# Two logit rows of an attention layer made in quarters during the first stage; a ring of nine slots instead of ten

**Profile.** How to read it: one execution, slowest core, us unless ns; L and a number is a source line. 1 busy time by engine, 2 the same in 40 slices (tenths; PEclk the granted TensorE clock), 3 DMA queues, 4 the chain that set the end, 5 groups by cost and what they waited for, 6 DMA issues and landing times.

```text
span 1782.8 us, 16449 instructions
## 1 busy us (share of the span) xinstructions
PE 1650.5 (93%) x5715; PEld 936.3 (53%) x5732; DVE 1312.1 (74%) x1255; ACT 1015.0 (57%) x819; POOL 320.3 (18%) x241
## 2 busy tenths in 40 slices
PE   6979999999897588898888999999999999999998
PEld 4634444444443477787777865444444444444443
DVE  4798877789879999999999913212399999953331
ACT  3588888887999988889878721000244544400000
POOL 1000000000205102120121212000001011057770
PEclk9999999999998799999999999999999999999999
DMA  9788888887664244454443549888500000199993
GB/s 328 249 283 306 274 291 275 288 287 265 206 212 142 94 149 170 148 208 171 172 164 149 178 169 315 282 281 278 189 0 0 12 0 12 31 327 359 366 363 132
DMA packets 158573, 362.11 MB, mean 203 GB/s; under 512 B 8481, under 2 KB 17569, under 8 KB 154289
## 3 DMA queue, kind: packets, MB, share of 16 engines
q1 hardware_dynamic: 112466, 276.86, 44.5%
q10 hardware_dynamic: 40176, 69.74, 11.9%
q0 software_dynamic: 5872, 14.75, 2.5%
HBM read 355.01 MB, written 6.31 MB: 203 GB/s over the span
## 4 chain that ended last, share of the span: by engine, by line
PE 58%; DVE 19%; issue 12%; ACT 9%; DMA 1%; SPq 0%; POOL 0%; DVEq 0%; ACTq 0%; POOLq 0%
PE ps L461 22%; PE ps L435 11%; PE ps L448 10%; DVE work L1256 6%; PE ps L669 4%; DVE adj_ring L1178 3%; DVE adj_ring L1175 3%; ACT adj_ring L850 3%; PE ps L566 3%; DVE work L1260 1%; ACT work L860 1%; ACT work L828 1%; ACT work_small L828 1%; PE ps L493 1%; DVE work L1119 1%
## 5 line engine op out<-in xcount | busy, mean ns | idle before, releaser
L669 PE MATMUL ps<-work 128*128 128x512 f32 x512 | 261.7, 593 | 1.8 <-issue 0.7
L435 PE MATMUL ps<-adj_ring,table_a 128*128 128x512 f32 x512 | 231.3, 598 | 1.9 <-DMA adj_ring<-in_adjT 1.6
L574 PE MATMUL ps<-work,table_a 128*128 128x256 f32 x1024 | 227.9, 382 | 2.6 <-ACT table_a L766 2.6
L461 PE MATMUL ps<-adj_ring,table_a 128*128 128x512 f32 x512 | 221.3, 593 | 0.8 <-ACT table_a L946 0.7
L448 PE MATMUL ps<-work,table_b 128*128 128x512 f32 x432 | 201.3, 614 | 14.6 <-ACT work L808 14.6
L574 PEld LDWEIGHTS ps<-work,table_a 128*128 128x128 f32 x1024 | 193.6, 191 | 28.0 <-ACT table_a L766 2.9
L566 PE MATMUL ps<-ident,adj_ring 128*128 128x128 f32 x1024 | 136.3, 290 | 70.3 <-ACT work L860 41.3
L461 PE MATMUL ps<-adj_ring,table_b 128*128 128x512 f32 x448 | 195.8, 594 | 0.0
L566 PEld LDWEIGHTS ps<-ident,adj_ring 128*128 128x128 f32 x1024 | 121.4, 149 | 94.3 <-ACT work L860 49.3
L1349 POOL TENSOR_TENSOR small<-small,columns 128x4 f32<-128x4 f32 x16 | 57.9, 3620 | 628.8 <-DVE small L1070 628.8
L461 PEld LDWEIGHTS ps<-adj_ring,table_a 128*128 128x128 f32 x512 | 96.8, 190 | 119.9 <-issue 119.8
(11 more groups left out here) (171 smaller groups left out, 2195.2 us busy)
## 6 DMA issues: line engine op xcount, KB each, us to landing
adj_ring<-in_adjT SPq DMA_DIRECT2D x184, 1024.0 KB, 6.8
adj_ring<-in_adjT ACTq DMA_DIRECT2D x64, 1024.0 KB, 5.7
adj_ring<-in_adj SPq DMA_DIRECT2D x32, 2048.0 KB, 7.8
work<-in_adjT SPq DMA_DIRECT2D x8, 1024.0 KB, 9.9
work<-in_inlT SPq DMA_DIRECT2D x8, 512.0 KB, 12.1
x_feat<-in_x SPq DMA_DIRECT2D x4, 512.0 KB, 9.6
f_bc<-f_row SPq DMA_DIRECT2D x1, 2048.0 KB
table_plain<-h_stage POOLq DMA_DIRECT2D x8, 256.0 KB, 6.0
```

The lines of the kernel that those rows point to most:

```text
L435: mm = nc.tensor.matmul(bank(0), Ga[:, CT * c + k, :], A[:, n % STREAMS, k * BW:(k + 1) * BW], start=False, stop=c == NC - 1 and k == CT - 1)
L461: mm = nc.tensor.matmul(acc(b), G[:, CT * c + k, :], src(c, k), start=(c == 0 and k == 0), stop=(c == NC - 1 and k == CT - 1))
L574: mm = nc.tensor.matmul(acc2[:, h * 256:(h + 1) * 256], Ga[:, j, :], src[:, j - NT // 2 * part, :], start=j == 0, stop=j == NT - 1)
L669: nc.tensor.matmul(bank(b), z_st[u], zT[:, j * BW:(j + 1) * BW], start=True, stop=False)
```

**Starting point.**

| what | before |
|---|---|
| time, median of 3 runs | 1789.81 us |
| the profiled execution's own time | 1784.49 us |
| its span | 1782.8 us |
| granted TensorE clock, mean | 0.977 of full speed |
| TensorE matmul / VectorE / ScalarE busy, share of the span | 93% / 74% / 57% |
| DMA, whole span | 362.11 MB, mean 203 GB/s |
| first layer's last chunk ends, in the trace | about 449 us |
| first operation of `logits` on rows 0 and 1 | 588 to 601 us |
| four rows in the middle of the third layer, from 900.85 to 957.93 us | 57.1 us |
| last `logits` operation of the last row ends | about 1028 us |

**Task.**

```python
h = relu(layernorm(x)); x = x + relu(concat([h, adj @ h]) @ W.T + b)       # first layer
h = relu(layernorm(x))                                                     # second layer
mask = (adj < 0.5) & ~eye(N)
S = where(mask, exp(-(1/adj - 1/mu)**2 / (2*sigma**2)), 0)
x = x + S @ (h @ W + B)
h = relu(layernorm(x))                                                     # third layer
in_fts = inlayer2 @ W1.T
f1 = in_fts @ w2 + b2; f2 = in_fts @ w3 + b3
logits = adj * (f1[:, None] + f2[None, :])
bias = -1e9 * (1 - (adj > 0))
x = x + softmax(leaky_relu(logits, 0.01) + bias, axis=1) @ h
...                                                                        # fourth layer: propagation, top 4 of a distance matrix
```

**Change tried.** Rows 8 and 20 of the third layer (`BEFOREHAND`) get their logits in the joint first stage. Each is made in four quarters of 128x1024, eight jobs in all, one every four units beginning with unit 8: a quarter of f2 (once for both rows) and of the raw row are loaded, ScalarE makes the penalty (after unit 10's turn comes up), VectorE the three operations and a maximum per quarter, and ScalarE issues the store to a table in the chip's memory. In the row loop the two rows are loaded from that table in the place of the raw rows, and `penalty` and `logits` are left out for them; the order of the penalties of the others is by their place in `LATER`. The quarter buffers take what was slot 9, so the ring has nine slots up to unit 44 and eight after it (before: ten up to unit 49), and VectorE's lead over TensorE is seven units instead of eight. A counting semaphore is merged with another to free one; this part of the diff, and the declarations, are left out below.

```diff
@@ -41,22 +41,27 @@
 DADDS = 2 * NC
 STREAMS = 4
 RAWS = 4
-PARTS = 10
+PARTS = 9
 LAST_PARTS = 8
-LEAD = 8
+LEAD = 7
+BEFOREHAND = (8, 20)
+JOBS = 4 * len(BEFOREHAND)
+JOB_STEP = 4
+LOAD_AT, PENALTY_AT, STORE_AT = 8, 10, 11
 TURN_LAG = 5
 WIDE = 6
 AHEAD = 2
 EARLY_ROW = 11
+LATER = [r for r in range(NT) if r not in BEFOREHAND]
 UNITS = ([(c, i) for c in range(NC - 1) for i in range(WIDE)] + [(c, WIDE) for c in range(NC - 1)]
          + [(NC - 1, i) for i in range(WIDE + 1)] + [(c, WIDE + 1) for c in range(NC)])
 NU = len(UNITS)
 PART_OF = [k % PARTS if k < 5 * PARTS else (k - 5 * PARTS) % LAST_PARTS for k in range(NU)]
 BEFORE = [max((j for j in range(k) if PART_OF[j] == PART_OF[k]), default=None) for k in range(NU)]
 LAST_OF_PART0 = max(k for k in range(NU) if PART_OF[k] == 0)
-RESULT_AT = [3, 8] + [WIDE * b + PARTS - 8 for b in range(2, NB)]
-ROWS_AT = [6] + [WIDE * b + PARTS - 4 for b in range(1, NB)]
-TURNED_AT = [7] + [WIDE * b + PARTS - 2 for b in range(1, NB)]
+RESULT_AT = [3, LEAD] + [WIDE * b + PARTS - 8 for b in range(2, NB)]
+ROWS_AT = [LEAD - 2] + [WIDE * b + PARTS - 4 for b in range(1, NB)]
+TURNED_AT = [LEAD - 1] + [WIDE * b + PARTS - 2 for b in range(1, NB)]
 LAST_OF = [max(k for k in range(NU) if UNITS[k][1] == i) for i in range(NB)]
 BESIDE = {0: 0, 1: 1, 3: 2, 4: 3, 6: 4, 7: 5}
 TOP = 4
@@ -82,6 +87,8 @@
     table4_dram = nc.dram_tensor("table4_plain", (N, P), F32, kind="Internal").ap()
     table4s_dram = nc.dram_tensor("table4_scaled", (N, P), F32, kind="Internal").ap()
     f2_row = nc.dram_tensor("f2_row", (N,), F32, kind="Internal").ap()
+    first_rows_dram = nc.dram_tensor("logits_beforehand", (len(BEFOREHAND) * P, N), F32, kind="Internal").ap()
+    first_rows = first_rows_dram.rearrange("(t p) j -> p t j", p=P)
     table4_rows = table4_dram.rearrange("(t p) d -> p t d", p=P)
     table4s_rows = table4s_dram.rearrange("(t p) d -> p t d", p=P)
 
@@ -126,9 +133,13 @@
         ve1, nmean1, rstd1, nmr1 = (wide[:, 32 * i:32 * (i + 1)] for i in range(4))
 
 
-        W0x, W0n, W1 = E[:, 0:128], E[:, 128:256], E[:, 256:384]
-        b1_bc = E[:, 512:640]
-        Wf = E[:, 640:896]
+        W0x, W1, b1_bc = E[:, 0:128], E[:, 128:256], E[:, 256:384]
+        Wf, W0n = E[:, 384:640], E[:, 640:768]
+        part_pen = E[:, 384:896].bitcast(BF16)
+        f2_part, row_part = f2_bc[:, 2048:3072], f2_bc[:, 3072:4096]
+        mx_parts = col[:, 20:28]
+        mx_two = col[:, 28:32]
+        mx_before, neg_before, nm_before = col[:, 20:22], col[:, 22:24], col[:, 24:26]
         dsum = E[:, 1024:2048]
 
         pen = [E[:, :].bitcast(BF16), Q[:, 0:2048].bitcast(BF16)]
@@ -199,6 +210,10 @@
         def raw_of(k):
             return A[:, STREAMS + k % RAWS, :]
 
+        def job_of(k, first):
+            n, rest = divmod(k - first, JOB_STEP)
+            return n if rest == 0 and 0 <= n < JOBS else None
+
         def squared_on_vector(k):
             return k % 2 == 0 or k >= 40
 
@@ -337,7 +353,11 @@
                     sp.dma_start(f2_row.unsqueeze(0), f2_bc[0:1, :]).then_inc(f2_moved, 16)
 
             def load_row(r):
-                sp.dma_start(row_of(r), adj_v[:, r, :]).then_inc(row_in[r % RS], 16)
+                if r in BEFOREHAND:
+                    sp.wait_ge(part_out, 16 * JOBS)
+                    sp.dma_start(row_of(r), first_rows[:, BEFOREHAND.index(r), :]).then_inc(row_in[r % RS], 16)
+                else:
+                    sp.dma_start(row_of(r), adj_v[:, r, :]).then_inc(row_in[r % RS], 16)
 
             def load_early(c):
                 if c:
@@ -817,15 +838,41 @@
                 nc.scalar.activation(yT[:, :], acc1(i), ACT.Copy).then_inc(acc_copied[1], 1)
 
             def penalty(r):
+                i = LATER.index(r)
                 act.wait_ge(row_in[r % RS], 16 * (r // RS + 1))
-                if r >= 2:
-                    act.wait_ge(mx_ok, r - 1)
-                elif r == 1:
+                if i >= 2:
+                    act.wait_ge(mx_ok, JOBS + i - 1)
+                elif i == 1:
                     act.wait_ge(used[1], LAST_OF_PART0 + 1)
                 else:
                     act.wait_ge(g_ok[0], NB)
                     act.wait_ge(deg_mm, NB)
-                nc.scalar.activation(pen[r % 2], row_of(r), ACT.Exp, scale=-STEEP, bias=lnbig_c).then_inc(pen_ok, 1)
+                    act.wait_ge(mx_ok, JOBS)
+                nc.scalar.activation(pen[i % 2], row_of(r), ACT.Exp, scale=-STEEP, bias=lnbig_c).then_inc(pen_ok, 1)
+
+            def load_part(n):
+                q, i = divmod(n, len(BEFOREHAND))
+                cols = slice(N // 4 * q, N // 4 * (q + 1))
+                if i == 0:
+                    act.wait_ge(f2_moved, 16)
+                    act.wait_ge(t_ok, n)
+                    act.dma_start(f2_part, f2_row[cols].partition_broadcast(P)).then_inc(part_in, 16)
+                if n:
+                    act.wait_ge(part_out, 16 * n)
+                act.dma_start(row_part, adj_v[:, BEFOREHAND[i], cols]).then_inc(part_in, 16)
+
+            def part_penalty(n):
+                act.wait_ge(part_in, 16 * (n + n // len(BEFOREHAND) + 2))
+                if n:
+                    act.wait_ge(mx_ok, n)
+                else:
+                    act.wait_ge(s_g, NB)
+                nc.scalar.activation(part_pen, row_part, ACT.Exp, scale=-STEEP, bias=lnbig_c).then_inc(pen_ok, 1)
+
+            def store_part(n):
+                q, i = divmod(n, len(BEFOREHAND))
+                act.wait_ge(l_ok, n + 1)
+                act.dma_start(first_rows[:, i, N // 4 * q:N // 4 * (q + 1)], row_part).then_inc(part_out, 16)
 
             act.wait_ge(dconst, 8)
             for k in range(NU):
@@ -836,7 +883,13 @@
                         normal_rows(0, b, stage, [(h_turned[0], b)])
                     if k == TURNED_AT[b]:
                         copy_turned(0, b)
+                if job_of(k, PENALTY_AT) is not None:
+                    part_penalty(job_of(k, PENALTY_AT))
                 inverse(k)
+                if job_of(k, STORE_AT) is not None:
+                    store_part(job_of(k, STORE_AT))
+                if job_of(k, LOAD_AT) is not None:
+                    load_part(job_of(k, LOAD_AT))
                 if k == NU - 1:
                     penalty(0)
                 if k:
@@ -846,8 +899,13 @@
             kernel(NU - 1)
 
             def weights(r):
-                act.wait_ge(l_ok, r + 1)
-                nc.scalar.activation(row_of(r), row_of(r), ACT.Exp, bias=nm[:, r % RS:r % RS + 1],
+                if r in BEFOREHAND:
+                    act.wait_ge(row_in[r % RS], 16 * (r // RS + 1))
+                    shift = nm_before[:, BEFOREHAND.index(r):BEFOREHAND.index(r) + 1]
+                else:
+                    act.wait_ge(l_ok, JOBS + 1 + LATER.index(r) + 1)
+                    shift = nm[:, r % RS:r % RS + 1]
+                nc.scalar.activation(row_of(r), row_of(r), ACT.Exp, bias=shift,
                                      accum_out=rsum[:, r:r + 1]).then_inc(p_ok, 1)
 
             def copy_weights(r):
@@ -885,8 +943,8 @@
                 weights(r)
                 if g and s == 3:
                     copy_turned(2, g - 1)
-                if r + 2 < NT:
-                    penalty(r + 2)
+                if r in LATER[:-2]:
+                    penalty(LATER[LATER.index(r) + 2])
                 if g and s == 1:
                     copy_result(g - 1)
                 copy_weights(r)
@@ -1119,10 +1177,43 @@
                     nc.vector.scalar_tensor_tensor(part_of(k), part_of(k), imu2_c, part_of(k),
                                                    ALU.subtract, ALU.mult).then_inc(u_sq, 1)
 
+            def logits_part(n):
+                q, i = divmod(n, len(BEFOREHAND))
+                r = BEFOREHAND[i]
+                if n == 0:
+                    dve.wait_ge(f1_ok, 1)
+                dve.wait_ge(part_in, 16 * (n + q + 2))
+                dve.wait_ge(pen_ok, n + 1)
+                nc.vector.scalar_tensor_tensor(row_part, f2_part, f1_col[:, r:r + 1], row_part,
+                                               ALU.add, ALU.mult).then_inc(t_ok, 1)
+                dve.wait_ge(t_ok, n + 1)
+                nc.vector.tensor_tensor_reduce(out=row_part, in0=row_part, in1=part_pen, scale=1.0, scalar=-3.0e38,
+                                               op0=ALU.subtract, op1=ALU.max,
+                                               accum_out=mx_parts[:, 4 * i + q:4 * i + q + 1]).then_inc(mx_ok, 1)
+                dve.wait_ge(mx_ok, n + 1)
+                nc.vector.scalar_tensor_tensor(row_part, row_part, SLOPE2, row_part, ALU.mult, ALU.max)\
+                    .then_inc(l_ok, 1)
+                if n == JOBS - 1:
+                    maxima_of_parts()
+
+            def maxima_of_parts():
+                v = mx_parts.rearrange("p (i q) -> p i q", q=4)
+                two = mx_two.rearrange("p (i q) -> p i q", q=2)
```

(43 more changed lines are left out.)

**Predicted.** It took VectorE to bound the row loop, TensorE the joint stage and ScalarE the units alone between them. Row loop -17, ring and lead +6, joint stage +2 us gave -9 us: 1781 us, range 1771 to 1793.

**Effect.** Slower: a run takes 0.83% more time than it did.

| | before | after |
|---|---|---|
| time, median | 1790.24 us (4 runs) | 1804.74 us (4 runs, 1801.49 to 1808.08) |
| ratio, after to before | | 1.0083, 95% interval 1.0069 to 1.0098 |
| span of the profiled execution | 1782.8 us | 1799.8 us |

The kernel is slower by 14.5 us. Two entries of the table ahead of the prediction need a word. 588 and 601 us are when ScalarE's first two `weights` begin; VectorE's first `logits` operation begins at 571.25 us. And the first layer's last chunk ends at about 443.9 us; what ends at 449 us is `degrees` behind it.

A forecast was written before the change was run, and what follows sets the result against it.

The forecast's parts named there:

- The row loop, -17 us forecast: Third layer's row loop: taking two rows (26.6 us) off VectorE, which sets the pace, gives back 17 us.
- The rate on which it rests: Row loop from row 8 on: TensorE and ScalarE can go at about 13.5 us a row instead of 14.3.
- the sum: Whole kernel: -17 + 6 + 2 = -9 us, from 1789.8 to 1781 us.
- The joint stage, +2 us forecast: Joint stage: eight jobs put 27 us on VectorE, idle 19% there; most hides, 2 us lost.
- late chunks: Joint stage: chunks that come late are what the 2 us of loss is counted for.
- Traffic, part of the same 2 us: Joint stage: about 10 MB more move at a DMA share of 0.84; most hides, 2 us for late chunks.
- Ring and lead, +6 us forecast: After the first layer's stream: one unit less is ready, so ScalarE makes one more there, 6.0 us lost.
- The way to the other side: Row loop's hand-over returns only 5 us; joint stage and lead lose 6 us each: 1797 us; slower by over 0.2%: 0.14.

**Why the prediction was wrong.**

The outcome, 14.5 us slower (1.0083, 1.0069 to 1.0098), has one main cause: the work moved from a place where it was worth almost nothing to one where it cost. In the joint stage VectorE's part of the eight jobs costs 8.0 us. With their three operations cut to 16 columns and all else as in the changed kernel, the time was 6.5 us above the kernel before instead of 14.5. The trace puts it in two places: two of the eight jobs stand right ahead of `table1`, an addition on VectorE that TensorE's next small product, `degrees`, waits for, and the two block boundaries behind them took 8.1 us more. The shorter ring and lead, run alone, cost 5.1 us (1795.03 us, 1.0032, 1.0019 to 1.0044). The row loop gave back little: with VectorE's work and the penalties of rows 8 and 20 left out of the kernel before, it took 1785.22 us, some 5 us less (0.9981, 0.9966 to 0.9996), and in the traces its row loop was only 0.5 us shorter (443.2 for 443.7 us).

- **The row loop, -17 us forecast.** This step failed. The rate on which it rests, assumed and not read from a row, was nearly right: it gave TensorE and ScalarE 13.5 us a row by themselves, and with VectorE almost without work in 24 rows they took 54.85 us for four, 13.7 a row. What was wrong is that 26.6 us of removed work was taken as a lead that these engines would work off over 24 rows. VectorE's order has an addition of the attention result every four rows, which waits for TensorE, and the logits of each row wait for a penalty that ScalarE makes two rows behind, so VectorE can't keep a lead past the next of them. In the changed kernel it stood 10.5 us at 742.83 us and 12.95 us at 913.57 us, 23.5 of 26.6 us. A left-out row then speeds up its own group of four at most: the groups with these waits took 54.04 and 56.56 us for 56.98 and 57.10 before (55.82 and 57.66 with the two rows left out of the kernel before), and the ones behind them 57.1 to 57.3 again. Even with 303 us of VectorE's work gone from 24 rows, only 17 us came back.
- **A wait that the sum didn't have.** With a row left out, ScalarE makes a penalty one row earlier and stands for the row's load: 4.0 us in the changed kernel's row loop, 4.9 us when rows 8 and 20 were left out alone, 12.9 us when 11 and 23 were (1788.7 us, ratio 0.9999, 0.9988 to 1.0009). That these waits cost time isn't shown: the row loops of the last two took 443.2 and 443.3 us.
- **The joint stage, +2 us forecast.** This term was mis-sized, and for another reason than late chunks. VectorE's 19% idle share was counted as free room for 27 us (29.8 us measured). But the idle time lay in waits for TensorE at block boundaries (in the kernel before 23.7 us ahead of `table1` and 20.1 us behind `degrees`, from 98 to 450 us), and the jobs of units 18 and 30 stand in just that place: they pushed `table1` past the moment when TensorE needs it. TensorE's waits for VectorE there were 6.0 us, one, in the kernel before, 10.7 us, one, with ring and lead alone, and 15.0 us, three, in the changed kernel. So the jobs added only 4.3 us of waiting; most of the rest of the 8.1 us lies in slower matmuls at the second of the two. After the gap of 2.64 us ahead of 355.80 us the granted clock was 0.50, the lower level, from 356 to 362 us, and that boundary alone cost 6.2 us.
- **Traffic, part of the same 2 us.** That it hides was right: with all loads and stores in place and most of VectorE's part gone, TensorE was busy for all of 200 to 440 us at 320 GB/s and a DMA share of 0.92, and the joint stage took 360.1 us, for 361.7 with ring and lead alone.
- **Ring and lead, +6 us forecast.** The size was right: 5.1 us measured (3 to 8 by the interval). That it fits so well is in part luck, as the forecast had one place and the traces have two. The stretch of the units alone, which it meant, grew by 5.3 us, and by 4.5 us with ring and lead alone. The other place is the rows' copy moved ahead of unit 5, where ScalarE waited 8.4 us for GpSimd, and TensorE's wait near 141 us grew from 6.0 to 10.6 us; with ring and lead alone the joint stage grew by 4.0 us.
- **The way to the other side.** The prediction's own way to slower, the hand-over holding the loop so that 5 us come back, with 6 us lost in the joint stage and 6 to the lead, is near what happened, with the joint stage worse than it said. Slower by over 0.2% had a chance of 0.14, and 1797 us was still too low.

The terms by medians: 5.1 (ring) + 8.0 (VectorE's part of the jobs) = 13.1 us; the rest of 14.5 us is the jobs' other work less what the loop gives, +1.4 us net, which is within the spread of the runs. How large each of these two is stays open. So does how much the early row copy costs, what a left-out row gives with the penalties kept at their old places, and what the change would cost with the two jobs placed behind `table1`: none of these was run.

The busy shares misled here. The Trainium skill, page "Perfetto Trace Analysis", section "Identifying the Most-Contended Engine", calls the engine with the highest occupancy the most contended and has it optimized first; for TensorE it goes by the share of weight loads and not by that of matmuls. From 820 to 900 us VectorE was that one, 78.71 of 80 us, for 61.78 us of TensorE's weight loads and 70.97 us of ScalarE. Taken as a forecast of what comes back, this fails here: the run with 11% of VectorE's time filled measured 4% less per four rows (54.85 for 57.1 us). The measurement decides: TensorE and ScalarE, each about 89% busy, wait for each other and were within 2.3 us per four rows of being the limit.

**What to carry to other kernels.**

When one engine is 98% busy and two others that hand work to each other are near 90%, make the first one's work tiny in a trial kernel before moving any of it: what then comes back is the most that any move can bring. Idle share in another stage is free only if the moved work doesn't stand ahead of something that a busy engine waits for; here six of eight jobs found such a place and two didn't, so look at what follows each piece in its engine's program. An engine that runs through a fixed program keeps a lead only up to its next wait on the others, so removing two rows of 24 here shortened two groups of four a little and the rest not at all.

**What the runs showed that was not expected.**

- A busy share of 89% on each of TensorE and ScalarE was nearly saturation: with VectorE out of the way they rose only to 91.31 and 88.75 us of 100, and the rest of their time was waiting for each other.
- How long TensorE stood doesn't say by itself what the gap costs. In the changed kernel a gap of 1.70 us ahead of 249.75 us was followed by matmuls at the usual 3.60 us for eight, and the one of 2.64 us ahead of 355.80 us by eight in 5.19 us. In the run with the addition moved, whose code is the same in this stage, the same gap of 1.70 us was followed by eight in 5.67 us, with a granted clock of 0.69 from 250 to 260 us.
- Moving one addition by one row in the program, with no work added, cost 29 us (1833.94 for 1804.74 us), more than the whole change. In the traces the row loop was 26.5 us longer.
